# One attention kernel, the row maxima brought under Q by a small DMA and a head's transfers cut into pieces

**Profile.** How to read it: one execution, slowest core, us unless ns; L and a number is a source line. 1 busy time by engine, 2 the same in 40 slices (tenths; PEclk the granted TensorE clock), 3 DMA queues, 4 the chain that set the end, 5 groups by cost and what they waited for, 6 DMA issues and landing times.

```text
span 3256.3 us, 62592 instructions
## 1 busy us (share of the span) xinstructions
PE 3116.1 (96%) x24336; PEld 2182.1 (67%) x24336; DVE 2009.8 (62%) x4114; ACT 1743.5 (54%) x3501; POOL 1778.5 (55%) x1066
## 2 busy tenths in 40 slices
PE   7999699999999599999999999999999999999998
PEld 5667588888888466666666666666666666666665
DVE  7999633333333177666666676666666766766662
ACT  5666333333333046565666666665666666656665
POOL 0000022222222156876777868777778687777786
PEclk9999899999999779999999999999999999999999
DMA  6777631111111630431413404314134043041200
GB/s 249 272 272 276 271 130 41 48 48 48 32 46 52 98 45 2 59 40 21 59 14 47 60 1 59 40 21 59 17 44 59 2 60 43 18 59 23 38 8 8
DMA packets 251056, 227.01 MB, mean 70 GB/s; under 512 B 206347, under 2 KB 206347, under 8 KB 241324
## 3 DMA queue, kind: packets, MB, share of 16 engines
q1 hardware_dynamic: 250796, 223.45, 31.2%
HBM read 135.34 MB, written 88.08 MB: 69 GB/s over the span
## 4 chain that ended last, share of the span: by engine, by line
PE 57%; DVE 5%; ACT 2%; issue 1%; DMA 1%; SPq 0%; DVEq 0%
PE st L1115 15%; PE mx L1091 15%; PE pv L1129 13%; DVE pmax L1288 4%; PE misc L1152 3%; PE misc L1158 2%; PE misc L1102 2%; PE misc L1166 2%; ACT p L1243 1%; PE misc L1148 1%; PE misc L1141 1%; PE st L1118 1%; PE mx L1094 1%; DVE yh L1315 1%; PE misc L1175 1%
## 5 line engine op out<-in xcount | busy, mean ns | idle before, releaser
L1288 DVE TENSOR_REDUCE pmax<-mx 128x1 f32<-128x512 f32 (+3 forms) x2304 | 1355.4, 637 | 680.9 <-PE mx L1091 547.1
L1243 ACT ACTIVATE p<-st 128x512 f32<-128x512 f32 (+3 forms) x2304 | 1142.7, 584 | 776.3 <-PE st L1115 612.1
L1349 POOL TENSOR_TENSOR acc<-acc,p 128x1024 f32<-128x1024 f32 x544 | 1293.6, 2378 | 71.5 <-POOL acc L1349 30.6
L1091 PE MATMUL mx<-kst,qst 96*128 96x512 f32 (+3 forms) x2304 | 941.9, 413 | 51.9 <-DMA vh<-v_tokens 35.9
L1115 PE MATMUL st<-qst,kst 98*128 98x512 f32 (+3 forms) x2304 | 944.2, 411 | 11.5 <-ACT p L1243 6.4
L1115 PEld LDWEIGHTS st<-qst,kst 98*128 98x128 f32 x2304 | 438.3, 190 | 300.2 <-issue 186.0
L1091 PEld LDWEIGHTS mx<-kst,qst 96*128 96x128 f32 x2304 | 442.8, 192 | 215.1 <-DVE pmax L1288 126.7
L1129 PE MATMUL pv<-p,vh 128*32 128x512 f32 x3584 | 442.3, 604 | 0.3 <-issue 0.3
L816 PE MATMUL gu<-m_x_hi,wt 128*128 128x512 f32 x1024 | 399.7, 390 | 20.1 <-DMA wt<-w_ternary 20.1
L817 PE MATMUL gu<-m_x_lo,wt 128*128 128x512 f32 x1024 | 399.3, 390 | 0.0
L1349 POOL TENSOR_TENSOR acc<-p 128x1024 f32<-128x1024 f32 x112 | 266.3, 2378 | 204.9 <-ACT p L1243 201.3
(11 more groups left out here) (121 smaller groups left out, 3667.7 us busy)
## 6 DMA issues: line engine op xcount, KB each, us to landing
qst<-qk_split SPq DMA_DIRECT2D x96, 256.0 KB, 12.9
kst<-qk_split SPq DMA_DIRECT2D x96, 256.0 KB, 18.1
qk_split<-e_hi SPq DMA_DIRECT2D x64, 256.0 KB, 2.6
qk_split<-e_lo SPq DMA_DIRECT2D x64, 256.0 KB, 3.1
wq<-w_mlp SPq DMA_DIRECT2D x8, 1536.0 KB, 7.9
w_ternary<-wqo SPq DMA_DIRECT2D x16, 768.0 KB, 5.8
wt<-w_ternary SPq DMA_DIRECT2D x7, 1536.0 KB, 22.3
m_x_hi<-xn_split SPq DMA_DIRECT2D x9, 1024.0 KB, 4.8
```

The source lines that it names most:

```text
L1091: last = pe.matmul(mx[p % BANKS][:, 0:w], qst[b][0:ROWS, q], kst[b][0:ROWS, kc * G:kc * G + w], start=True, stop=kc < g)
L1243: act.activation(pt[n % RING][:, j, w], st[(TPG * n + j) % BANKS][:, w], ACT.Exp, scale=SCALE).then_inc(p_ready, 1)
L1288: dve.reduce_max(pmax[k % 2][:, t, kc:kc + 1], mx[p % BANKS][:, 0:w], axis=AX.X).then_inc(mx_read, 1)
L1349: own.step(pool.tensor_tensor(out, a, b, ALU.add))
```

**Timings so far.**

- time, median of 3 runs: 3256.25 us (3256.25 to 3258.83)
- the profiled execution's own time, its span: 3258.09 us, 3256.3 us
- granted TensorE clock, mean: 0.978
- TensorE matmul, busy: 3116.1 us, 96%
- VectorE, busy: 2009.8 us, 62%
- ScalarE, busy: 1743.5 us, 54%
- GpSimd, busy: 1778.5 us, 55%
- data moved by DMA: 227.01 MB, 251,056 packets, 206,347 of them under 512 B

**Task.**

```python
def _L0_attn_ref(hidden_states, w_qkv, b_qkv):      # B, S, D = 1, 4096, 512; 16 heads of 32
    qkv = jnp.einsum('bsd,ed->bse', hidden_states, w_qkv) + b_qkv
    qkv = qkv.reshape(B, S, H, 3 * hd)
    ...
    q = q * cos + _rotate_half(q) * sin
    k = k * cos + _rotate_half(k) * sin
    scores = jnp.einsum('bhqd,bhkd->bhqk', q, k) / norm
    causal = jnp.tril(jnp.ones((S, S), dtype=bool))[None, None]
    scores = jnp.where(causal, scores, mask_value)
    attn = jax.nn.softmax(scores, axis=-1)
    out = jnp.einsum('bhqk,bhkd->bhqd', attn, v)
    return jnp.transpose(out, (0, 2, 1, 3)).reshape(B, S, D)
...
x = x + _L0_attn_ref(xn, ...) + _L0_ffn_ref(xn, ...)
```

**Change tried.** A group's maxima are laid out as 8 columns (2 parts x 4 tiles), turned by one transpose into 8 lines of 128, copied by ScalarE into a tile `lines`, and written from there by a DMA of 4 KB on ScalarE's queue into the two rows of 512 under Q. The scores of a group wait for that DMA. The max chunks run 16 quads ahead and not 14. The distance by which a turn stands ahead of its group's first quad, three quads, is now a name and stays 3. A head's twelve loads of Q and K, eight pieces of V, and eight pieces of the output of the head before are issued one per quad, from quad 5 of a head on; V has semaphores of its own, on which only the first product with V of a head waits.

```diff
-    LEAD = 14
+    LEAD = 16
+    ROW_LEAD = 3
...
-    LOADS = 13 * DMA
+    LOADS = 12 * DMA
+    PIECES = 8
+    VT = NT // PIECES
+    LOAD_AT = 5
...
-        at = min(limit - 1, begins[ended[n]] - 3)
+        at = min(limit - 1, begins[ended[n]] - ROW_LEAD)
...
-        nm = [sb(f"nm{b}", [P, TPG, MROWS], F32R) for b in range(GROUPS)]
+        nm = [sb(f"nm{b}", [P, MROWS, TPG], F32R) for b in range(GROUPS)]
...
+        lines = [sb(f"lines{b}", [MROWS * TPG, P], F32R) for b in range(GROUPS)]
...
         @block.sync
...
+            def load_rows_of(h, i):
...
+                sp.dma_start(dst[to, :].bitcast(F32), S["qk"][qk, hl, h // 8, ab, block, :]).then_inc(qk_loaded[b], DMA)
+
+            def load_values(h, i):
+
+                t = slice(i * VT, (i + 1) * VT)
+                sp.dma_start(vh[h % 2][:, t, :], S["v"][t, :, h * HD:(h + 1) * HD].rearrange("n p d -> p n d")).then_inc(v_loaded[h % 2], DMA)
+
+            def load_y(h):
+                sp.dma_start(yh[h % 2][:, :, :], S["y"][h]).then_inc(y_loaded[h % 2], DMA)
+
+            def store_out(h, i):
+
+                t = slice(i * VT, (i + 1) * VT)
+                sp.dma_start(out_v[h][:, t, :], yh[h % 2][:, t, :]).then_inc(out_stored[h % 2], DMA)
+
+            for i in range(12):
+                load_rows_of(0, i)
+            for i in range(PIECES):
+                load_values(0, i)
+            load_y(0)
+            for n in range(RUN):
+                h, at = n // QUADS, n % QUADS
+                if at >= LOAD_AT and at < LOAD_AT + 12 and h + 1 < HEADS:
+                    sp.wait_ge(p_ready, TPG * n)
+                    if at == LOAD_AT and h >= 1:
+                        sp.wait_ge(fold_done, NG * h)
+                    load_rows_of(h + 1, at - LOAD_AT)
+                i = at - LOAD_AT - 12
+                if 0 <= i < PIECES and h + 1 < HEADS:
+                    sp.wait_ge(p_ready, TPG * n)
+                    load_values(h + 1, i)
+                i = at - LOAD_AT - 12 - PIECES
+                if 0 <= i < PIECES and h >= 1:
+                    sp.wait_ge(p_ready, TPG * n)
+                    sp.wait_ge(out_ready, h)
+                    store_out(h - 1, i)
+                if at == QUADS - 1 and h + 1 < HEADS:
+                    if h >= 1:
+                        sp.wait_ge(out_stored[(h - 1) % 2], PIECES * DMA * ((h - 1) // 2 + 1))
+                    load_y(h + 1)
+            sp.wait_ge(out_ready, HEADS)
+            for i in range(PIECES):
+                store_out(HEADS - 1, i)
...
         @block.tensor
...
-                    pe.wait_ge(qkv_loaded[b], LOADS * (1 + h // 2))
+                    pe.wait_ge(qk_loaded[b], LOADS * (1 + h // 2))
...
-                for t in range(TPG):
-                    last = pe.transpose(misc[0:MROWS, t * P:(t + 1) * P], nm[kk % GROUPS][:, t, :].bitcast(F32),
-                                        K["ident"][:, :])
-                last.then_inc(nmt_ready, 1)
+                pe.transpose(misc[0:MROWS * TPG, 0:P], nm[kk % GROUPS][:, :, :].rearrange("p r t -> p (r t)").bitcast(F32),
+                             K["ident"][:, :]).then_inc(nmt_ready, 1)
...
-                    pe.wait_ge(qrow_ready, group(n) + 1)
+                    kk = group(n)
+                    pe.wait_ge(row_loaded[kk % GROUPS], DMA * (kk // GROUPS + 1))
...
+                if q == 0 and k == 0:
+                    pe.wait_ge(v_loaded[h % 2], PIECES * DMA * (1 + h // 2))
...
         @block.scalar
...
-            def rows(kk):
-
-                b, g = kk // NG % 2, ORDER[kk % NG]
+            def lines_of(kk):
+
+                b = kk % GROUPS
                 act.wait_ge(nmt_ready, kk + 1)
-                act.activation(qst[b][ROWS:ROWS + MROWS, g * G:(g + 1) * G], misc[0:MROWS, :], ACT.Copy).then_inc(qrow_ready, 1)
+                if kk >= GROUPS:
+                    act.wait_ge(row_loaded[b], DMA * (kk // GROUPS))
+                act.activation(lines[b][:, :], misc[0:MROWS * TPG, 0:P], ACT.Copy).then_inc(line_ready, 1)
+
+            def spread(kk):
+
+                b, h, g = kk % GROUPS, kk // NG, ORDER[kk % NG]
+                act.wait_ge(line_ready, kk + 1)
+                act.dma_start(qst[h % 2][ROWS:ROWS + MROWS, g * G:(g + 1) * G].bitcast(F32),
+                              lines[b][:, :].bitcast(F32)).then_inc(row_loaded[b], DMA)
...
                 if n in rows_at:
-                    rows(rows_at[n])
+                    lines_of(rows_at[n])
+                    spread(rows_at[n])
```

More of the change, by code:

```diff
@@ L1026, in attend @@
         ones_set = sem("ones_set")
-        qkv_loaded = [sem(f"qkv_loaded{b}") for b in range(2)]
+        qk_loaded = [sem(f"qk_loaded{b}") for b in range(2)]
+        v_loaded = [sem(f"v_loaded{b}") for b in range(2)]
         y_loaded = [sem(f"y_loaded{b}") for b in range(2)]
@@ L1031, in attend @@
         gmax_ready = sem("gmax_ready")
-        nm_ready, nmt_ready, qrow_ready = sem("nm_ready"), sem("nmt_ready"), sem("qrow_ready")
+        nm_ready, nmt_ready, line_ready = sem("nm_ready"), sem("nmt_ready"), sem("line_ready")
+        row_loaded = [sem(f"row_loaded{b}") for b in range(GROUPS)]
         st_ready, p_ready = sem("st_ready"), sem("p_ready")
@@ L1052, in _ @@
             out_v = out.rearrange("(t p) (h d) -> h p t d", p=P, d=HD)
[L1053 to L1056, removed]
+            def load_rows_of(h, i):
+                b, ab, part = h % 2, i // 6, i % 3
                 block = slice(HD // 2 * (h % 8), HD // 2 * (h % 8 + 1))
[L1058 to L1071, removed]
@@ L1072, in _ @@
-            for h in (HEADS - 2, HEADS - 1):
-                sp.wait_ge(out_ready, h + 1)
-                sp.dma_start(out_v[h], yh[h % 2][:, :, :]).then_inc(out_stored[h % 2], DMA)
+                at = HD // 2 * ab
+                if i % 6 < 3:
+                    rows, hl = ((0, 0), (1, 0), (2, 1))[part]
+                    dst, qk = qst[b], 0
+                else:
+                    rows, hl = ((0, 0), (1, 1), (2, 0))[part]
+                    dst, qk = kst[b], 1
+                to = slice(rows * HD + at, rows * HD + at + HD // 2)
@@ L1075, in _ @@
+            sp.wait_ge(out_ready, HEADS)
+            for i in range(PIECES):
+                store_out(HEADS - 1, i)
             for b in range(2):
-                sp.wait_ge(out_stored[b], HEADS // 2 * DMA)
+                sp.wait_ge(out_stored[b], PIECES * HEADS // 2 * DMA)
         @block.tensor
@@ L1122, in values @@
             def values(n):
-                h, _, g, q = quads[n]
+                h, k, g, q = quads[n]
                 pe.wait_ge(p_ready, TPG * (n + 1))
+                if q == 0 and k == 0:
+                    pe.wait_ge(v_loaded[h % 2], PIECES * DMA * (1 + h // 2))
                 if q == 0 and copied_by[group(n)] > 0:
@@ L1186, in _ @@
                     if kk >= 1:
-                        pe.wait_ge(qrow_ready, kk)
+                        pe.wait_ge(line_ready, kk)
                     turn_maxima(kk)
@@ L1200, in _ @@
                 if n in rows_at:
-                    pe.wait_ge(qrow_ready, rows_free)
+                    pe.wait_ge(line_ready, rows_free)
                     if folds_free > 0:
@@ L1262, in _ @@
             for kk in range(ahead_groups):
-                rows(kk)
+                lines_of(kk)
+                spread(kk)
             exps(0, range(TPG))
@@ L1357, in negate @@
                 pool.sem_inc(pool_gate, 1)
-                own.step(pool.tensor_copy(parts[:, :, 0], m[:, :]))
-                pool.tensor_tensor(parts[:, :, 1], m[:, :], parts[:, :, 0].bitcast(F32),
+                own.step(pool.tensor_copy(parts[:, 0, :], m[:, :]))
+                pool.tensor_tensor(parts[:, 1, :], m[:, :], parts[:, 0, :].bitcast(F32),
                                    ALU.subtract).then_inc(nm_ready, 1)
```

**After the run.** Faster: a run takes 0.65% less time than it did.

The kernel after took 3236.22 us (median of 4 runs, 3234.81 to 3237.86); the kernel before, on the same chip, 3257.5 us (3256.25 to 3258.83). The ratio is 0.9935, 95% interval 0.9918 to 0.9952: 21 us less, where 38 us less had been forecast.

What follows compares the result with a forecast made beforehand. TensorE was taken to bound the steady part. The terms summed as 3256 - 33 - 7 + 3 + 5 = 3224 us; the full 42 us and less stall would give 3210; likeliest 3218 us, range 3193 to 3246.

Steps and rivals of the forecast that it cites:

- The transposes: Turning a group's maxima on TensorE: one transpose for four saves 42 us over 127 groups, 80% of it counted, 33 us.
- ScalarE has room: ScalarE's smaller copy out of PSUM, against a DMA issue and a wait for that copy: counted as nothing.
- The wait for the row: Scores waiting for a group's row by DMA: 4.7 us from turn to use fits barely; 5 us of stalls counted.
- The strongest way to the other side: Row DMA behind a load piece takes over 4 us; 80 groups stall TensorE 1 us each, giving about 3270 us.
- The pieces: Loads cut into pieces over a head: only move work between times at which nothing waits for it; no gain counted.
- The start: Start of the stage: TensorE no longer stands until head 0's V has landed; 7 us off the 35.9 us wait.
- Two more quads of maxima ahead: Start of the stage: 8 more chunks take 4.4 us there, under half of that later; plus 3 us.

**Why the forecast was right in direction and too large.**

**Main cause.** The 21 us came from two halves of the change. The kernel before with only the loads and stores cut into pieces, one a quad, and V's own semaphore took 3242.1 us, 16.7 us less than before; with V's semaphore alone it took 3257.9 us, no gain. So cutting the transfers of a head into pieces and spreading them made most of the gain, for the larger part by ending single stops of TensorE of 2 to 4 us inside the burst that they had formed. The maxima's new way, with the max chunks two quads further ahead, added only about 6 us net (3242.1 to 3236.2), since its 33 us of saved transposes were mostly eaten by what the DMA brought: its issue held ScalarE, and once a head its row came late.

That 3236 us lies inside the forecast range of 3193 to 3246 us is in part luck. Two terms had been put at nothing, the pieces and ScalarE; they were worth about 16 us less and up to 26 us more, and largely cancel.

**The transposes: right.** The forecast was that three of four transposes fewer a group save 42 us on TensorE, 33 us after what VectorE hides. With the one transpose repeated four times the kernel took 3269.7 us, 33 us more, while TensorE's busy time rose by 41 us.

**ScalarE: the step that failed.** The forecast counted nothing for the DMA issue that ScalarE got in exchange for a shorter copy: "ScalarE has room". It is busy 54% of the span, but that is an average. A DMA issue held it for 0.62 us in each of 128 groups, more than the 0.33 us that the smaller copy spares (0.58 to 0.25 us), and right there TensorE stands with its three score banks full: its waits for exponentials grew from 6.4 to 19.3 us, 15 us of it within 2.2 us after the start of such an issue. With SyncE issuing the same DMA the kernel took 3210.1 us, 26 us less, and these waits were 3.6 us. That is the largest error: a cost that had been set to zero. The price of an issue was in the trace of before: SyncE's twelve loads were issued 0.4 to 0.5 us apart. The Trainium skill, page "DMA: Bandwidth & Descriptors", section "Issuing engines are not separate DMA queues", says that the time a sequencer takes to initiate a DMA is usually small relative to the DMA. Here it was 0.62 us for a 4 KB DMA whose row was in place 2.3 us after the issue began, a quarter, and on an engine that the bottleneck waits for it was the larger loss.

**The wait for the row: right mechanism, too small.** The forecast was 5 us of stalls, since a row has 4.7 us from turn to use and a piece of a load beside it can make it late. With no piece issued just ahead of the row that matters, the kernel took 3224.5 us, 12 us less, and no matmul waited for a row. From issue to use that row took 3.2 us or less with no piece ahead, 3.7 to 4.4 us with one piece of 256 KB ahead and 4.2 to 5.0 us with two. The strongest way to the other side that had been named, stalls of 1 us in five groups of a head, did not come: one group a head stood, 0.46 to 1.12 us on the matmul. Its price, about 3270 us, was also too low by the forecast's own terms: 3256 - 33 - 7 + 3 + 80 is 3299. The kernel with two pieces ahead lost part of that, at 3255.5 us. The same page of the Trainium skill says, under "Queues, rings and completion order" (HWDGE ordering), that the write of the semaphore lands only after every earlier write of that DMA engine, across its queues. That agrees with a row on ScalarE's queue that is late behind a piece on SyncE's; the runs show the lateness, not which write was waited for.

**The pieces: the second failed step, in the other direction.** The forecast said that they "move work between times at which nothing waits for it", thus zero. They gained about 16 us. In the kernel before, 11 of 15 heads took 129.1 to 129.7 us and four 130.4 to 133.8; with pieces all 15 took 129.1 or 129.2. Set against the kernel with pieces, the heads of before lost 13.2 us in all, 10.2 of it in the three heads that hold the stops of 3.55, 2.38 and 2.31 us. The trace of before could have shown it: heads of one and the same program should take one and the same time. With V's semaphore alone the same heads were slow again.

**What TensorE stood for in those stops: its next instructions.** The traces show it by counting, and no run was made for it. Between the ends of two such stops lie 15,104 records of TensorE (matmuls, weight loads and those of its sequencer), which is 59 times 256, both times in the kernel before and both times with V's semaphore alone. The queue named `instruction` (`q8`) moved packets of 16,384 bytes, 156 of them from 1170 us to the end for 40,150 records of TensorE in the kernel before, and 153 for 39,373 in the kernel after: one for 256 records. In all six stops one such packet ended 1.3 to 1.5 us before TensorE went on. It had started 7.4 to 9.2 us after TensorE had passed the record 256 before the one at which it stood; at the same three places of the kernel with pieces it started between 1.1 us before and 1.2 us after that record. The stops lie in the store of the output of a head, 512 KB in 4096 packets under 512 B, with the DMA engines full (a share of 1.2 to 1.4 in the kernel before). Six heads are 15,104 records, so the same place of a head meets the end of a lot of 256 only in every sixth, and the stops are six heads apart. Which of the burst's transfers makes the packet late was not tried apart, nor cutting without spreading; the other 3 of the 13.2 us are not explained.

**The start: too large.** 7 us had been forecast for not waiting for head 0's V at the start of the stage; the wait fell from 35.9 to 33.4 us, 2.5 us. Two more quads of maxima ahead put 4.6 us in front of the first scores (32.7 to 37.2 us), of which the forecast netted 3; what comes back later was not measured, since no run changed that distance alone.

**The sum.** The single effects don't add up: 33 us saved, 26 and 12 us lost and some 3 for the longer distance of the max chunks would leave minus 8, where plus 6 was measured. The 26 us are more than the issue had cost: with SyncE issuing, TensorE's waits for exponentials are 3.6 us, below the 6.4 us of before, and against the kernel with pieces alone that kernel is 32 us faster (3242.1 to 3210.1), about the worth of the transposes. In the profiled executions the plus 6 is made of 6.3 us lost until the first output group is finished (at 1207.9 us with pieces alone, 1214.2 after), 0.79 us gained in each of 15 heads, and 1 us at the end.

**What to carry to other kernels.**

A DMA issue is work of the engine that issues it: 0.62 us on ScalarE was more than the 0.33 us by which its copy had become shorter, and moving it to SyncE gave 26 us. So issue from an engine for which the bottleneck does not wait, whatever its busy share. A small DMA whose landing is waited for should go out ahead of the large pieces, or far from them. And where equal passes of a loop take unequal times, look for a burst of transfers first, and for what else has to pass through it: cutting one up and spreading it over the pass gained 16 us here without taking any work away.

**What the runs showed that was not expected.**

- TensorE stood 2.2 to 3.6 us, with no wait on a semaphore in the profile, in the burst of a head, each time a multiple of 256 of its records apart, until just after a packet of 16 KB of instructions had come; the granted clock of the windows behind the longest was 0.59 and 0.84, near the lower level of 1.2 GHz in the first of them.
- With two pieces ahead of the row the clock fell after waits of 1.45 to 1.75 us in four heads, and after none of 1.42 us or less; yet stops of 2.38 and 2.31 us in the kernel before were followed by windows at 1.00. With V's semaphore alone a stop of 2.64 us was followed by 0.75 and one of 2.82 us by 1.00. What tells them apart stays open.
- The issue of a DMA of 4 KB took 0.62 us on ScalarE and on SyncE alike (620/621/1262 ns min, median, max on ScalarE), that of a 256 KB piece 0.30 us on SyncE in the kernel after.
